# A graph layer and a mixture of experts: GpSimd's addition of b2 between the two halves of the row scatters

### Which function is being tuned?

```python
def reference(x, adj, ...):                      # x 8x1024x128, adj 8x1024x1024, float32
    n = layernorm(x)
    h = (eps * n + adj @ n) @ W1 + b1            # hidden 512
    x = x + silu(rmsnorm(h, rms_weight)) @ W2 + b2
    n = layernorm(x)
    score = n @ Wg.T + bg                        # 8 experts, the best 2, softmax over them
    for e in range(8):
        y = relu(n @ F1[e].T + fb1[e]) @ F2[e].T + fb2[e]
        x = x + combine[..., e:e+1] * y
    return x
```

### What was edited?

In a step, the four scatters of the first choice are moved ahead of the wait for the normalised batch and the addition of b2; the four of the second choice stay behind it. The set of instructions is the same. Odd steps have no addition of b2, and their order does not change.

```diff
                 if isinstance(g, int) and g == 0:
                     pool.wait_ge(s_const, 16 * 9)
+                if has(g, 3) and g != NG + 1:
+                    scatter_rows(g, par, 0)
                 if par == 0 and has(g, 0):
                     pool.wait_ge(s_xn, b * 2 + 2)
                     pool.sem_inc(s_turn, 1)
                     x_plus_b2(b)
                 if has(g, 3):
-                    for c in range(2):
-                        if not (isinstance(g, int) and g == NG + 1 and c == 0):
-                            scatter_rows(g, par, c)
+                    scatter_rows(g, par, 1)
```

### What does the profiler show before the change?

The page is one execution under the profiler, slowest core; times in us unless marked ns, Lnnn a source line. Parts: engine busy times, 40 slices in busy tenths (PEclk is TensorE's granted clock), DMA queues, the critical chain, the costliest instruction groups (busy, mean ns, idle before and its releaser), DMA issues. The chain is left out here.

```text
span 701.6 us, 13635 instructions
## 1 busy us (share of the span) xinstructions
PE 594.9 (85%) x4143; PEld 545.7 (78%) x4143; DVE 456.0 (65%) x1389; ACT 360.4 (51%) x852; POOL 384.7 (55%) x473
## 2 busy tenths in 40 slices
PE   1789998989999998999866499999999999999400
PEld 1667887878888887888755399999999999899400
DVE  2458889898898888888745345555555544555173
ACT  3267585866758586675533344544444454444200
POOL 4233267767676866767575135555555555455500
PEclk9999999999999999999985599999999999999855
DMA  7962344332344433245412556556555555463099
GB/s 262 325 205 90 121 152 147 126 116 74 144 151 152 152 100 114 96 144 152 152 43 82 208 200 209 178 184 213 187 198 179 199 184 195 158 207 125 2 398 320
DMA packets 59760, 116.49 MB, mean 166 GB/s; under 512 B 8399, under 2 KB 35072, under 8 KB 59688
## 3 DMA queue, kind: packets, MB, share of 16 engines
q1 hardware_dynamic: 50792, 98.62, 41.4%
q0 software_dynamic: 8896, 17.00, 7.2%
HBM read 61.80 MB, written 25.63 MB: 125 GB/s over the span
## 5 line engine op out<-in xcount | busy, mean ns | idle before, releaser
L902 POOL DMA_INDIRECT parts<-adj_in,goes x150 | 145.7, 972 | 128.4 <-ACT adj_in L781 63.6
L852 POOL DMA_INDIRECT slots<-rows,dest x128 | 128.2, 1001 | 43.5 <-issue 38.3
L781 ACT ACTIVATE adj_in<-adj_in,share 128x128 f32<-128x128 f32 x150 | 49.4, 392 | 137.6 <-issue 125.8
L943 DVE TENSOR_TENSOR adjT_lo<-ps_t,adjT_hi 128x512 fp32r<-128x512 f32 x128 | 88.2, 690 | 34.2 <-ACT adjT_hi L664 31.2
L664 ACT ACTIVATE adjT_hi<-ps_t 128x512 fp32r<-128x512 f32 x128 | 76.5, 598 | 57.3 <-PE ps_t L466 56.8
L466 PE MATMUL ps_t<-ident,adj_in 128*128 128x128 f32 x512 | 79.5, 280 | 13.5 <-POOL adj_in L838 13.5
L466 PEld LDWEIGHTS ps_t<-ident,adj_in 128*128 128x128 f32 x512 | 66.2, 145 | 31.5 <-issue 14.9
L1128 DVE CAST goes<-adj_in 128x3 int32<-128x3 f32 x50 | 9.9, 198 | 106.4 <-DMA parts<-adj_in,goes 97.0
L459 PE MATMUL ps_agg<-adjT_hi,xn_hi 128*128 128x512 f32 (+1 forms) x152 | 70.2, 462 | 9.5 <-DVE adjT_lo L943 9.5
L628 PE MATMUL ps_g<-W2e,hn 128*128 x600 | 71.0, 275 | 0.0
L628 PE MATMUL ps_y<-W2e,hb 128*128 x600 | 71.0, 275 | 0.0
(11 more groups left out here) (170 smaller groups left out, 1298.4 us busy)
## 6 DMA issues: line engine op xcount, KB each, us to landing
adj_in<-in_adj SPq DMA_DIRECT2D x16, 2048.0 KB, 9.4
W1cur<-W1e SPq DMA_DIRECT2D x26, 512.0 KB, 3.1
adj_in<-slots SPq DMA_DIRECT2D x50, 196.5 KB, 2.5
xn_hi<-W1e SPq DMA_DIRECT2D x12, 512.0 KB, 3.1
xn_lo<-W1e SPq DMA_DIRECT2D x12, 512.0 KB, 3.1
W1e<-parts SPq DMA_DIRECT2D x4, 1024.0 KB, 8.3
adj_in<-parts SPq DMA_DIRECT2D x4, 1024.0 KB, 16.1
out<-x_all SPq DMA_DIRECT2D x8, 512.0 KB, 6.3
```

Of the source, the lines that this page charges most:

```text
L781: ins = act.activation(ye[ku][:, j, :], yb[ku % 2][:, j, :], ACT.Copy, scale=share[ku][:, j:j + 1])
L852: pool.indirect_dma_start(out=slots, out_offset=bass.IndirectOffsetOnAxis(ap=dest[1 - par][:, c, j:j + 1], axis=0), in_=rows[1 - par][:, c ...
L902: pool.indirect_dma_start(out=parts, out_offset=bass.IndirectOffsetOnAxis(ap=goes[ku][:, j:j + 1], axis=0), in_=ye[ku][:, j, :], in_offset ...
L943: dve.tensor_tensor(adjT_lo[m % 2][:, :], ps_t[m % 2][:, :], adjT_hi[m % 2][:, :].bitcast(FP32), ALU.subtract).then_inc(s_lo, 1)
```

### What were the times without the change?

| | |
|---|---|
| time, median of 3 runs | 697.27 us (695.8 to 702.06) |
| profiled execution, its own time | 703.35 us |
| its span | 701.6 us |
| TensorE (PE) busy | 594.9 us, 85% |
| VectorE (DVE) busy | 456.0 us, 65% |
| ScalarE (ACT) busy | 360.4 us, 51% |
| GpSimd (POOL) busy | 384.7 us, 55% |
| row scatters, L852, 128 of them | busy 128.2 us, idle before them 43.5 us |
| addition of b2, L843, 8 of them | 2.35 to 2.40 us each |
| scaling of hn, L1026, 32 instructions | 0.47 to 2.66 us, median 0.68 us |

### Faster or slower?

The edit cost 0.66% of the run time.

The changed kernel takes 703.09 us (median of 23 runs, 696.23 to 710.79) against 697.54 us for the kernel before (median of 23 runs, 693.84 to 702.06). The ratio is 1.0066, with a 95% interval of 1.0044 to 1.0088: slower, by 4.6 us if the ratio is taken. The ratio is of fast runs alone: it leaves out four slow ones of the changed kernel, from 707.13 us up, which the medians include. The forecast was 690 us, between 687 and 696.

A forecast was written before the change was run, and what follows sets the result against it. TensorE was taken to set the pace of the layer-one steps. Up to 8.9 us of its waits regained, less 1.3 us given back through GpSimd's queue, made 7.6 us and a forecast of 690 us, range 687 to 696.

The forecast's parts named there:

- What bounds the stretch: Layer-one steps: TensorE sets the pace, and GpSimd's own length reaches the end only where another engine waits for it.
- The old collision: Even steps: b2's addition clashes with VectorE's scaling of hn over SBUF; moving it returns up to 8.9 us.
- The new neighbours: The moved addition, starting near 196.5 us, meets small VectorE operations and PSUM reads as TensorE nears its second matrix product.
- The loss at GpSimd's queue: Even steps: GpSimd is about 0.4 us late with the next rstd, costing 1 to 1.5 us in six steps.
- The named way to the other side: Scatters clash with the scaling, the addition stretches the choice of experts; 1 us lost in each of seven steps, 704 us.

### Why was the prediction wrong?

**What bounds the stretch: right.** TensorE set the pace of the steps, and what counted was where it waited: at the same granted clock two steps take 40.61 us before and 41.23 us after, with TensorE busy for 38.56 us in both.

**The old collision: right, but for one step.** The prediction said that GpSimd's addition of b2 stretched VectorE's scaling of hn from 1.40 us to 3.04 us and cost TensorE 1.49 us in six even steps, 8.9 us in all, and that the move would end this. In steps 4 to 12 of the changed kernel the two scalings take 0.88 us together, less than the 1.4 us that were expected, and TensorE waits for them once, for 1.5 us, in step 2, which has no scatters to be moved. So 7.4 us came back of the 8.9 us; that one step was overlooked, and the term was 1.5 us too large.

**The new neighbours: wrong, and this is the main cause of the slowdown.** The prediction had the addition meet "small VectorE operations and reads of PSUM" and took the small ones to be harmless. Every even step from 4 to 14 has one that is not: the sum of the two choices, 32 numbers a partition with two inputs in SBUF, takes 3.00 us instead of 0.19 us and ends with the addition. TensorE waits 2.11 to 2.14 us for it in each of six steps, 12.7 us in all. Gained 7.4 us, lost 12.7 us: 5.3 us net, against 703.09 - 697.54 = 5.55 us measured.

The size of an instruction does not say what it loses. It loses what is left of the addition when it asks, so a short one loses as much as a long one. What decides is its inputs: in all but one of the instructions blocked here there were two in SBUF, and four runs of variants of the changed kernel show it. With the addition behind all eight scatters it overlaps only VectorE instructions that read one input from PSUM, or statistics of one input; none is stretched by more than 0.1 us, and the kernel takes 691.58 us. With three scatters ahead instead of four, the stall falls on the instruction met 1.3 us earlier in the queue, a scalar-tensor-tensor of 3.09 us instead of 0.18 us, and the kernel takes 705.91 us. With the sum of the choices written as a reduction of one input, that takes 0.22 us, and the next two-input instruction takes 2.86 us; 700.54 us. With the addition left out no stall is left; 684.61 us. The exception is the scaling of hn, which has one tensor as input and was blocked all the same (3.04 us for two, 0.88 us without the addition): one input alone makes an instruction safe only where it is a reduction or statistics, as far as these runs go.

The Trainium skill states on its page "SBUF — State Buffer", section "Who interferes with whom", that a VectorE instruction with two inputs in SBUF contends with a GpSimd instruction that reads SBUF, and that on trn2 a reduction never does. The traces agree: 3.00 us for two inputs, 0.22 us for the reduction. By the same section of the Trainium skill a VectorE instruction in a 2-port performance mode contends with GpSimd too, a mode that a scaling can enter, and whichever of the two is issued first has the ports for its whole length. The scaling of hn fits this, though no run here shows the mode.

**The loss at GpSimd's queue: right in kind, not what happened here, and too small.** The prediction took off 1.3 us because a shorter step would find GpSimd late with the next rstd, the reciprocal roots that VectorE needs for the rows. In the changed kernel the step did not get shorter, and GpSimd waited 0.99 us. With the addition behind all eight scatters, where the steps are shorter, GpSimd is late by 0.76 us to VectorE, and TensorE waits 0.53 to 0.58 us for the rows in each of five steps: 2.8 us, twice the estimate. The prediction's own numbers said more than its 0.4 us: a step 1.5 us shorter, with a wait of 0.44 us to use up, leaves GpSimd about 1.1 us late.

**The named way to the other side: half right.** It had the addition stretch the choice of experts that TensorE waits for, and gave 704 us. That is the mechanism, and the time was 703.09 us; but the closeness is partly luck, as it came from 1 us lost in each of seven steps, and what was lost is 0.6 us in each of five and 2.1 us in one. The other half, that the scatters would clash with the scaling as the addition did, did not happen: the scaling takes 0.88 us beside a scatter. But the forecast gave slower by over 1% a chance of 0.05 and the range ended at 696 us; the measured 0.66% lies within 1%, which had 0.42, and outside the range. The evidence against this lay in the trace of the kernel before: in step 14 the addition began 1.36 us after the scaling, met the choice of experts, and a two-input comparison took 1.18 us instead of 0.19 us. The prediction looked at one even step and one odd step and took them for all.

### What carries over to other kernels?

When work on GpSimd that reads SBUF is moved, list the VectorE instructions in the window where it lands by their inputs (two in SBUF, or a scaling from SBUF to SBUF like that of hn, or neither) and not by their length: a 0.19 us instruction can lose 2.8 us. Look first for one occurrence in the old trace that already fell in the new place; a slowest instance far above its line's median is such a one. The place to aim for is a stretch of PSUM reads, reductions and statistics, and it is worth checking that the GpSimd queue behind it still has that much time. In this kernel that place, behind all eight scatters, gave 691.58 us, where leaving the addition out gave 684.61 us.

### What did the runs show that had not been expected?

- VectorE can be blocked by an addition whose recorded start is still to come. The blocked instruction started 0.58 us (four scatters ahead), 0.65 us (three) and 0.45 us (reduction) before the recorded start of the addition, and ended 0.06, 0.06 and 0.04 us after its recorded end. A two-input instruction that started 0.81 us before (195.66 us against 196.47 us), and ended before the blocked one started, was not touched. On the page "Perfetto Trace Analysis", section "GPSIMD Engine Instruction", the Trainium skill calls the recorded span of a GpSimd instruction unreliable; these rows agree, by about half a microsecond.
- The blocking also goes the other way. In step 0 VectorE splits a weight matrix by a subtraction with two inputs in SBUF, L1015, which takes 0.69 us where the addition is left out. In the kernel before it started after the addition, and took 2.67 us; in the changed kernel it happened to start 0.32 us ahead of the addition's recorded start, took 0.91 us, and it was the addition that took longer, 2.83 us instead of 2.35 us. So being ahead of the recorded start by under half a microsecond does not always lose, and what sets the limit is open. Before, and then after:

```profile
25.69 2.35 POOL L843 TENSOR_TENSOR x_all<-x_all,b2s 128x1024 f32<-128x1024 f32 x1
25.92 2.67 DVE L1015 TENSOR_TENSOR W_lo<-hb,W_hi 128x512 fp32r<-128x512 f32 x1 [0.96 <-ACT W_hi L714]
```

```profile
25.36 0.91 DVE L1015 TENSOR_TENSOR W_lo<-hb,W_hi 128x512 fp32r<-128x512 f32 x1 [1.52 <-ACT W_hi L714]
25.68 2.83 POOL L843 TENSOR_TENSOR x_all<-x_all,b2s 128x1024 f32<-128x1024 f32 x1
```

- The scatters, which are GpSimd's too, stretch no two-input instruction: the whole choice of experts runs at 0.18 to 0.19 us an instruction beside them. The first scatter, beside the scaling of hn, takes 1.18 us itself, against 0.97 us for the later ones.
- GpSimd's diagonal additions stretch the scaling a little: up to 1.39 us for its two instructions in the odd steps of the changed kernel, where they overlap, and 0.88 us in its even steps 4 to 12, where they do not.
